# TensorE's span loop of a Macaron block written out as straight passes

## The edit

The hardware loop becomes a Python loop. TensorE gets the same projections, joins, gram products and sums in the same order, as three straight copies. `i` is then an integer, so the counts in the `wait_ge` calls and the offsets into `XNT` are constants and not computed from a register.

```diff
             gram(0, True)
             q_sums(0, True)
-            with pe.Fori(0, SG - 1) as i:
+            for i in range(SG - 1):
                 project(i + 1, False, range(6))
                 join_first(i)
                 project(i + 1, False, range(6, NP))
                 join_second(i)
                 gram(i + 1, False)
                 q_sums(i + 1, False)
```

## What the kernel has to compute

```python
x = x + 0.5 * ffn(layernorm(x), Wr, br, W1, b1, W2, b2)    # 8 experts, capacity 512
x = x + attn(layernorm(x), ...)
x = x + 0.5 * ffn(layernorm(x), Wr, br, W1, b1, W2, b2)

def attn(hs):
    q = silu(causal_conv4(hs @ Wq.T, wq_conv))              # k and v in the same way
    beta, gamma, mix = sigmoid(hs @ Wb.T), sigmoid(hs @ Wdec.T), sigmoid(hs @ Wmix.T + mix_bias)
    q, k = l2norm(q), l2norm(k); v = v * beta; kb = k * beta
    A = where(strict_lower, -(kb @ k.T), 0)                 # per chunk, 32 x 32
    for i in range(1, 32):
        A[i, :i] += A[i] @ A[:, :i]
    A = A + I; u = A @ v; w = A @ kb
    for each chunk:                                         # S is carried along
        u_new = u - w @ S
        o = q @ S + where(lower, q @ k.T, 0) @ u_new
        S = S + k.T @ u_new
    o = (1 - mix) * o + mix * ema(v, gamma)
    return (rms_norm(o) * onorm_w) @ Wo.T
```

## Baseline

| | before |
|---|---|
| median of 3 runs | 607.98 us |
| profiled execution | 605.81 us, span 604.0 us |
| PE busy | 357.8 us (59%) |
| DVE busy | 301.3 us (50%) |
| POOL / ACT busy | 180.2 us / 165.6 us |
| mean granted TensorE clock | 0.805 of full speed |
| PE span loop (189.3 to 331.4 us of the span) | three passes |
| instruction queue q8 | 40 packets, 0.66 MB |

### Its profile

One profiled execution on the slowest core, in us unless ns is written; L12 is line 12 of the kernel. 1 busy time (PEld: TensorE's weight loads), 2 busy tenths in 40 slices (PEclk: granted clock), 3 DMA queues, 4 the chain that ended last, 5 costly groups with the idle time before them and its releaser, 6 DMA issues. The chain is left out here.

```text
span 604.0 us, 19386 instructions
## 1 busy us (share of the span) xinstructions
PE 357.8 (59%) x8130; PEld 250.8 (42%) x8130; DVE 301.3 (50%) x957; ACT 165.6 (27%) x295; POOL 180.2 (30%) x213
## 2 busy tenths in 40 slices
PE   0762036603978967976986048899998670027600
PEld 0751024401434444445445045787887570015300
DVE  6697001109656746645844921477777586001105
ACT  1221012301792332242242012455453220002300
POOL 4037726760012132114114040000000017736760
PEclk9999998855998977976976559999999555558855
DMA  9911132314003023013014032000000001132319
GB/s 221 285 37 49 53 96 78 103 56 126 1 7 108 0 61 94 1 42 112 1 29 123 0 91 22 3 1 0 0 0 2 17 9 54 53 96 68 112 48 278
DMA packets 46853, 38.28 MB, mean 63 GB/s; under 512 B 13084, under 2 KB 38192, under 8 KB 46800
## 3 DMA queue, kind: packets, MB, share of 16 engines
q1 hardware_dynamic: 42704, 29.09, 17.8%
q0 software_dynamic: 4096, 8.43, 4.2%
HBM read 22.42 MB, written 15.07 MB: 62 GB/s over the span
## 5 line engine op out<-in xcount | busy, mean ns | idle before, releaser
L608 PE MATMUL bank<-XNT,cw 128*128 (+1 forms) x192 | 86.5, 607 | 3.2 <-issue 2.5
L437 POOL DMA_INDIRECT expert_rows<-XG,VKA x64 | 62.0, 969 | 80.2 <-DVE XG L1153 65.3
L444 POOL DMA_INDIRECT token_rows<-W x64 | 61.3, 957 | 43.2 <-DVE W L1180 24.6
L569 PE MATMUL bank<-ident,W 128*128 128x128 f32 x64 | 12.5, 327 | 78.0 <-DMA W<-expert_rows 78.0
L608 PEld LDWEIGHTS bank<-XNT,cw 128*128 128x128 f32 x192 | 36.7, 194 | 48.8 <-issue 47.7
L530 PE MATMUL bank<-ident,VKA 128*128 128x128 f32 x96 | 23.1, 391 | 52.1 <-DVE VKA L1211 24.4
L569 PEld LDWEIGHTS bank<-ident,W 128*128 128x128 f32 x64 | 8.7, 163 | 92.2 <-DMA W<-expert_rows 63.4
L530 PEld LDWEIGHTS bank<-ident,VKA 128*128 128x128 f32 x96 | 17.5, 214 | 57.0 <-DVE VKA L1211 26.6
L630 PE MATMUL bank<-KQ 32*32 32x64 f32 x1024 | 27.1, 288 | 15.7 <-DVE VKA L1278 14.2
L1180 DVE TENSOR_TENSOR W<-bank,XNT 128x512 f32<-128x512 f32 x8 | 5.5, 692 | 59.7 <-PE bank L582 59.7
L1180 DVE TENSOR_TENSOR W<-bank,VKA 128x512 f32<-128x512 f32 x8 | 5.5, 691 | 57.3 <-PE bank L582 57.3
(11 more groups left out here) (207 smaller groups left out, 810.3 us busy)
## 6 DMA issues: line engine op xcount, KB each, us to landing
W<-expert_rows SPq DMA_DIRECT2D x16, 258.0 KB, 2.7
XG<-token_rows SPq DMA_DIRECT2D x16, 256.0 KB, 4.9
W<-gate_rows SPq DMA_DIRECT2D x32, 128.0 KB, 2.8
MX<-gate_rows SPq DMA_DIRECT2D x64, 64.0 KB, 2.1
expert_rows<-XG SPq DMA_DIRECT2D x8, 258.0 KB, 7.2
X<-in_L_attn_hidden_states SPq DMA_DIRECT2D x4, 512.0 KB, 5.9
token_rows<-W SPq DMA_DIRECT2D x8, 256.0 KB, 5.9
out_x<-X SPq DMA_DIRECT2D x8, 256.0 KB, 3.4
```

The costliest lines, as they stand in the source:

```text
L437: g.indirect_dma_start(slots_d, bass.IndirectOffsetOnAxis(ap=sidx[:, n:n + 1], axis=0), XG[:, n, :], None).then_inc(s["scattered"], 16)
L444: g.indirect_dma_start(back_d, bass.IndirectOffsetOnAxis(ap=XE[e % 4][:, c, D:DI].bitcast(U32), axis=0), EO[e % 4][:, c, :], None).then_in ...
L569: last = tr(ps[e % 2][:, P * c:P * c + P], XE[e % 4][:, c, 0:D], ident[:, :])
L608: last = mm(ps[n % 4][:, :], cw[:, kind * KT + j, :], XNT[:, b, ds(s * 512 + j, 512)], start=j == 0, stop=j == KT - 1)
```

## Timing with the edit

The kernel now needs 1.5% more time.

The changed kernel takes 616.70 us (median of 4 runs, 613.95 to 620.90), against 607.54 us for the kernel before. The ratio is 1.0147, with a 95% interval of 1.0085 to 1.0209. Measured again later, with six runs, it was 617.66 us and 1.0139 (1.0100 to 1.0177). It is slower by 1.4 to 1.5%, some 9 us.

A forecast was written before the change was run, and what follows sets the result against it. TensorE was taken to pace the kernel between 189 and 331 us. Back-edge gaps of 2.48 us plus 0.5 us of longer sums gave 3.0 us: 608.0 - 3.0 = 605.0 us, range 600.5 to 608.8 us.

The forecast's parts named there:

- the two back edges: Ends of the first and second loop pass on TensorE: issue gaps of 1.30 and 1.18 us go in straight code, saving 2.48 us.
- The 0.5 us that were added for longer sums: Last sums before a back edge ran up to 0.5 us longer than those before the loop; 0.5 us more saved.
- the term for the code behind the passes: Joins and later code behind the last pass: issue gaps there may move, but no net gain or loss was counted.
- I expect them to move and not to go: Other issue gaps, 2.06 us in the first join and 2.71 us in the second, stay in straight code at changed places.
- the rest shifts as it is: Projections, waits and matmuls keep their order and number, so everything else only starts earlier, with no further change in time.
- The stop of 1.11 us: Issue gap in the join behind the loop, cited as a sign that straight code has such gaps as well.
- The way to the other side: Fetching about 3,300 more straight-code records adds a 2.71 us gap per pass ahead of the gate projection: net 5.1 us lost, 613 us.

## Afterwards

### Why the prediction was wrong

The kernel was forecast at 605.0 us, 3 us faster, and is some 9 us slower (616.70 against 607.54 us). Below, a stop is idle time of TensorE that the profile puts down to issue: no wait ends it that the profile shows. The joins behind the passes are the two groups of 256 small matmul records each that follow the last pass.

**The passes: right in kind and size.** The forecast took 3.0 us from the two back edges. From the start of the sums to the start of the next projections the kernel before took 3.79 and 3.34 us and the changed one 2.34 and 1.82 us, 2.97 us less. Of this, 2.48 us are the two stops at the back edges, which are gone. The 0.5 us that were added for longer sums came out as a number and not as a mechanism: the sums ahead of the first back edge took 2.49 us, and the same sums without the loop 2.50 us. In the profile the gain was given back: in the first pass by a longer stop in the join (2.65 against 2.06 us) and a late and slow chain on VectorE (a small operation of 2.30 us), in the third by a new stop of 1.15 us ahead of the last gram bank, so that the three passes and VectorE's solve take 156.77 us against 156.72 us. When the joins behind the passes were cut to a few matmuls in both kernels, so that only the passes differed, the straight kernel took 607.12 us and the loop kernel 608.40 us. Straight code did not make the passes slower.

**The step that failed** was the term for the code behind the passes, which was put at nothing: of the stops for instructions it said "I expect them to move and not to go", and of all else that "the rest shifts as it is". The stops were taken as a fixed toll that only changes its place. They are no fixed toll: in the two joins behind the passes they grew from 3.41 to 12.48 us in the profile, and the stretch from 15.50 to 23.44 us. That is 7.94 us of the 8.2 us between the spans. The stop of 1.11 us had been read from that very stretch, as a proof that straight code has stops, but the forecast did not ask how long it would be if the code lay otherwise.

**The main cause** is that TensorE ran out of instructions in the joins behind the passes, because writing the passes out had moved those joins within the blocks in which its instructions arrive. The blocks are of 256 instructions (16 KB packets; full groups of 128 matmul records, each with a weight load, between the stops). Two comparisons of timed runs show it. With these joins cut to a few matmuls, the straight kernel lost nothing against the loop kernel (607.12 and 608.40 us). With 40 instructions added ahead of the joins, and nothing else, the stops fell from 12.48 to 3.69 us and the kernel took 610.65 us (ratio to the kernel before 1.0032, against 1.0139 and 1.0147 without them).

What makes the stops long is read from the profiles and is less sure. In the kernel before, TensorE's long wait for VectorE's solve stood about 116 instructions into its block; the next block had come before the join began, and the first stop came after 198 records. In the changed kernel the wait came to stand about 76 instructions into its block. TensorE then waited 12.7 us with no instruction packet moving, and the next block came only when the join ran. It stopped after 89 records, and again at every block end, since a block runs in 1.90 us there and its first matmul ran 2.7 to 3.0 us behind its packet.

The Trainium skill, "Runtime: NRT & Kernel Launch", section "Instruction fetch mechanics", has the sequencer fetch the next page while it runs the current one, and calls the cost of a 16 KiB boundary mostly hidden. It also says that a taken branch to a target outside the current two pages breaks the prefetch, one reason why kernels prefer full unrolling. The traces agree on the size of a block and that the two back edges cost time and packets (1.30 and 1.18 us; 40 packets with the loop, 35 without). They disagree on hidden: among 32x32 matmuls, whose block of 256 instructions runs in 1.9 us, TensorE stopped at boundaries for up to 3.02 us in the passes of the changed kernel, and for 5.66 us beside the table loads. The measurement decides.

**The last stop, 5.66 us.** The last block came in the time of the table loads for the second feed-forward block. When the loads were made to wait for the joins, this stop was 1.82 us and the others stayed within 0.55 us. The timed runs did not become faster by it (616.77 us), so its weight in them is not known.

**The way to the other side** that the forecast named, one more stop in each pass and 613 us, had the right kind of cost at the wrong place. The extra stops came behind the passes, where 512 small records run with a long wait ahead of them. A kernel slower by over 1% had been given a chance of 0.05.

**What stays open.** First, when exactly the next block is asked for. In all four profiles of straight kernels with the wait at some 76 instructions (the changed kernel twice, once with the table loads later, once with 10 spare matmuls behind the wait) it came after the wait, and in the three with some 116 (the kernel before, and the changed one with 40 instructions more in either way) before it. But the loop kernel with 54 spare matmuls ahead of the wait also had it at some 76 instructions; its next block came before the wait ended, the first block end passed without a stop, and it took 609.09 us, no slower than without them. In the four, TensorE had come into that block out of a stop for instructions, in this one it had not; whether this is the reason was not tried. Nor does one number of instructions fit the waits elsewhere: in the first pass of the changed kernel 80 ahead of a wait were enough, while in the straight kernel with cut joins the wait ahead of the next stage had 108 and no packet came from 337.5 us to its end at 367.8 us.

Second, the medians do not follow the profiles closely. Moving 10 spare matmuls from ahead of the wait to behind it changed the profiled stops from 3.39 to 7.44 us and the median not at all (613.55 and 613.33 us). And with the 10 ahead of it, where the profile has no more stops in the joins than the kernel before, the median stayed 0.8% above that kernel. Each profile is one execution, executions of one straight kernel spread over 6 to 10 us, and the passes alone took 156.7 to 164.1 us in the profiles. That the joins behind the passes hold the loss rests on the pair of cut kernels and on the 40 instructions, not on the profiles alone; that it is the place of the wait, and not that of the joins' own matmuls, rests on the profiles alone.

### What to carry to other kernels

Where matmuls are so short that a block of 256 instructions runs faster than the next one arrives (here 1.90 us against 2.7 to 3.0 us behind its packet), a change that leaves every operation as it was, such as a loop written out, moves the block ends and can cost more than the back edge it removes. Count the records between stops put down to issue; if full groups are 128 records, look at which long wait stands early in a block, and whether an instruction packet moves during that wait. Such stops should be forecast with a range to either side, and a few cheap instructions ahead of the wait tell on the chip whether they matter.

### What was not expected of the hardware

- An idle TensorE does not fetch ahead: in 18 us, of which 12.7 us were one wait, no instruction packet moved, and the one that was needed 89 records later came only after it. It is no fixed rule: where 116 instructions of the block stood ahead of the wait, the packet had come before it.
- Block ends among 32x32 matmuls stopped TensorE for up to 3.02 us in the changed kernel's passes, longer than the 1.90 us in which a full block ran; at others it did not stop at all.
- 218 semaphore increments on TensorE ahead of a join stretched its idle time there from 14.53 to 30.87 us, which gives an estimate of 0.14 us for one. And 108 matmul records that all used one 32x32 corner of the array and one small region of a bank took 4.14 us, where 128 records that went round four corners and into different regions took 1.90 us; which of the two matters was not tried.
